# Repeated matmuls into an unused bank in TensorE's gaps of the last group

**Profiler page.** The page is one execution under the profiler, slowest core; times in us unless marked ns, Lnnn a source line. Parts: engine busy times, 40 slices in busy tenths (PEclk is TensorE's granted clock), DMA queues, the critical chain, the costliest instruction groups (busy, mean ns, idle before and its releaser), DMA issues.

```text
span 1533.4 us, 35984 instructions
## 1 busy us (share of the span) xinstructions
PE 1479.2 (96%) x15036; PEld 1120.3 (73%) x15036; DVE 1185.1 (77%) x2635; ACT 997.8 (65%) x1426; POOL 990.8 (65%) x507
## 2 busy tenths in 40 slices
PE   6899999999999999999999999999999999999978
PEld 5577777775668888786567887788566778877745
DVE  5888888846888888864788888884678888887255
ACT  5678888864157788875317888776514877787421
POOL 1589999961058988993008899997102899888400
PEclk9999999999999999999999999999999999999989
DMA  8122232211012222221002222221100122220000
GB/s 274 70 68 75 86 95 63 82 26 46 1 51 64 74 59 59 66 63 59 1 1 71 59 69 61 84 63 30 58 1 25 59 84 65 73 59 14 13 1 13
DMA packets 85235, 87.46 MB, mean 57 GB/s; under 512 B 58704, under 2 KB 76336, under 8 KB 85072
## 3 DMA queue, kind: packets, MB, share of 16 engines
q1 hardware_dynamic: 79504, 79.65, 17.5%
q10 hardware_dynamic: 5568, 5.51, 1.3%
HBM read 70.46 MB, written 1.84 MB: 47 GB/s over the span
## 4 chain that ended last, share of the span: by engine, by line
PE 86%; POOL 4%; DVE 3%; ACT 3%; issue 1%; DMA 1%; SPq 1%; DVEq 0%; ACTq 0%
PE o_ps L1119 28%; PE sc_ps L1096 25%; PE sc_ps L1035 17%; PE a_ps L1070 8%; PE a_ps L1035 4%; POOL p_hl L465 3%; ACT p_f L568 1%; DMA w<-in_wo 1%; PE o_ps L1070 1%; DVE sc_ps L851 1%; PE a_ps L1074 1%; POOL keys L454 1%; POOL keys L458 1%; DVE xn L794 1%; ACT p_hl L563 1%
## 5 line engine op out<-in xcount | busy, mean ns | idle before, releaser
L465 POOL TENSOR_TENSOR p_hl<-p_f,p_hl 125x896 f16<-125x896 f32 x384 | 720.0, 1895 | 366.9 <-ACT p_f L568 366.8
L1119 PEld LDWEIGHTS o_ps<-keys,p_hl 125*128 125x128 f16 x9216 | 532.4, 98 | 72.1 <-POOL p_hl L465 0.6
L1119 PE MATMUL o_ps<-keys,p_hl 125*128 125x129 f16 (+3 forms) x9216 | 562.0, 213 | 0.5 <-POOL p_hl L465 0.5
L1096 PE MATMUL sc_ps<-q_all,keys 128*125 128x448 f16 x2304 | 531.1, 355 | 7.6 <-ACT p_f L568 7.6
L851 DVE SCALAR_TENSOR_TENSOR sc_ps<-sc_ps,mask_c,shift_b 125x896 f32<-125x896 f32 x384 | 444.4, 1158 | 75.5 <-PE sc_ps L1096 64.5
L563 ACT ACTIVATE p_hl<-sc_ps 125x896 f16<-125x896 f32 x384 | 352.3, 917 | 194.9 <-DVE sc_ps L851 190.2
L794 DVE CUSTOM_DVE_ANT_0 xn<-a_ps,mask_b 128x500 f32<-128x500 f32 x609 | 396.2, 673 | 37.7 <-PE a_ps L1070 34.5
L1096 PEld LDWEIGHTS sc_ps<-q_all,keys 128*125 128x125 f16 x2304 | 297.2, 137 | 114.4 <-ACT p_f L568 12.1
L568 ACT ACTIVATE p_f<-sc_ps 125x896 f32<-125x896 f32 x384 | 351.3, 915 | 13.6 <-POOL p_hl L465 13.5
L1070 PE MATMUL a_ps<-keys,q_all 128*128 128x500 f16 x609 | 222.7, 374 | 12.1 <-ACT keys L520 6.6
L690 ACT ACTIVATE p_f<-sc_ps 128x448 f32<-128x448 f32 x56 | 30.5, 544 | 182.4 <-PE sc_ps L1035 182.4
(11 more groups left out here) (136 smaller groups left out, 1247.8 us busy)
## 6 DMA issues: line engine op xcount, KB each, us to landing
ct_f<-in_ctxT SPq DMA_DIRECT2D x32, 750.0 KB, 4.2
c_f<-in_ctx SPq DMA_DIRECT2D x32, 750.0 KB
mask_u<-in_maskT SPq DMA_DIRECT2D x32, 187.5 KB
q_all<-in_wqT SPq DMA_DIRECT2D x4, 512.0 KB, 8.4
w<-in_wo SPq DMA_DIRECT2D x2, 1024.0 KB, 14.0
p_f<-in_x ACTq DMA_DIRECT2D x4, 448.0 KB, 3.6
xg<-in_x ACTq DMA_DIRECT2D x4, 448.0 KB, 3.6
out<-xg ACTq DMA_DIRECT2D x4, 448.0 KB, 3.2
```

Source lines behind the costliest of these rows:

```text
L465: nc.gpsimd.tensor_tensor(p_hl[0:SP, k % NPB, 1, :], p_f[0:SP, k % 2, :], p_hl[0:SP, k % NPB, 0, :], ALU.subtract).then_inc(p_ready, 1)
L1096: mm = nc.tensor.matmul(sc_ps[k % 2][0:SP, a, 0:HALF], ct[u][kp][:, keys_k], q_all[:, b % GB, qp, a * HALF:(a + 1) * HALF], start=n_pass = ...
L1119: mm = nc.tensor.matmul(o_ps[:, bank, at:at + c1 - c0], p[:, t * 128:(t + 1) * 128], cv[u][0:SP, k, c + c0:c + c1], start=k == 0 and t in ...
```

**Old kernel.**

- median of 3 runs: 1536.88 us (1536.01 to 1536.98)
- profiled execution, its own time: 1535.23 us
- its span in the trace: 1533.4 us
- PE (TensorE, matmuls) busy: 1479.2 us (96%)
- DVE (VectorE) busy: 1185.1 us (77%)
- ACT (ScalarE) busy: 997.8 us (65%)
- POOL (GpSimd) busy: 990.8 us (65%)
- chain that ended last, share of PE: 86%

**Task.**

```python
x = x + tanh(g_xattn[0]) * xattn(layernorm(x), ctx_1024, mask, Wq, Wk, Wv, Wo)
x = x + tanh(g_ffn[0]) * ffn(layernorm(x), gate_w, router_bias, W1, W3, W2, sw1, sw3, sw2)

def ffn(x, ...):                       # X: all tokens
    scores = sigmoid(X @ gate_w.T)     # 8 experts
    _, idx = top_k(scores + router_bias, 2)
    w = take_along_axis(scores, idx, axis=1)
    w = w / clip(sum(w, axis=-1), 1e-12)
    gate_full = zeros((T, 8)).at[arange(T)[:, None], idx].set(w)
    y = einsum('eth,ehd->etd', silu(X @ W1[e]) * (X @ W3[e]), W2)
    out = einsum('etd,te->td', y, gate_full)
    return out + (silu(X @ sw1.T) * (X @ sw3.T)) @ sw2.T
```

**Change tried.** In the last group TensorE issues 28 copies of one matmul ahead of the transposes of xn, and 8 copies behind them, ahead of its wait for the split x. Each copy multiplies a 128x128 piece of weights by 448 columns of the queries and writes the second bank of `a_ps`, which nothing reads before it is written anew. The wait for `x2_ready` is left out in that group; the wait for `xn_ready` inside `transpose_x` comes behind it.

```diff
@@ -80,6 +80,7 @@
 N_GATED = -(-E * INTER // 128)
+IDLE_LN, IDLE_X = 28, 8
@@ -1166,6 +1167,11 @@
                 next_turn0 = (g + 1) * GROUP_TURNS
 
+                def idle_matmuls(number):
+
+                    for _ in range(number):
+                        nc.tensor.matmul(a_ps[:, 1, 0:GT], n_hl[0][:, 0, 0:128], q_all[:, :, 0, 0:T], start=True, stop=True)
+
@@ -1202,12 +1208,16 @@
                 if has_next:
                     pe.wait_ge(xt_ready, ln_next * KD + KD)
                     queries(g + 1, range(0, 2))
-                pe.wait_ge(x2_ready, g * NT + NT)
-                if has_next:
+                if has_next:
+                    pe.wait_ge(x2_ready, g * NT + NT)
                     queries(g + 1, range(2, TURN_X_AT))
+                if not has_next:
+                    idle_matmuls(IDLE_LN)
                 transpose_x(ln_own)
                 if has_next:
                     queries(g + 1, range(TURN_X_AT, LOGITS_AT))
+                else:
+                    idle_matmuls(IDLE_X)
                 pe.wait_ge(xt_ready, ln_own * KD + KD)
```

**Estimate beforehand.** The last group's serial path, with TensorE at half clock after idling, was taken to bound the time; 0.4 + 1.5 + 1.7 = 3.6 us saved gave 1533.3 us, range 1532.3 to 1535.3.

**After the run.** Change in run time: -0.16%.

| | before | after |
|---|---|---|
| median of 17 runs | 1536.44 us | 1533.39 us |
| lowest to highest | 1534.82 to 1537.05 | 1531.36 to 1535.23 |
| profiled execution, its own time | 1535.23 us | 1533.07 us |
| its span | 1533.4 us | 1531.3 us |
| mean granted clock of its span | 0.995 | 0.999 |

The ratio of the times is 0.9984, with a 95% interval of 0.9977 to 0.999: 0.16% faster, or 0.0016 x 1536.4 = 2.5 us (1.5 to 3.5 us). The medians lie 3.05 us apart.

What follows compares the result with a forecast made beforehand.

Steps and rivals of the forecast that it cites:

- The mechanism: Last group: TensorE idles 5.84 and 1.85 us, is granted half clock; repeated matmuls in both gaps should hold full clock.
- The terms of the sum: Last group's path at full clock: 0.4 us from transposes, 1.5 from logits, 1.7 behind the logits, 3.6 us in all.
- 0.4 us for the transposes of xn: Eight transposes after the layer norm, 0.93 us instead of 1.73; half lie on the path, gaining 0.4 us.
- 1.5 us for the logits: Logits after the split of x, 1.65 us at full clock instead of 3.15, gaining 1.5 us.
- 1.7 us for the hidden products: From logits to the gates' transposes, 6.55 us before; VectorE's routing gives gates 4.82 us after the logits, gaining 1.7 us.
- The fills: 28 matmuls, 5.1 us, in the first gap and 8, 1.5 us, in the second; both shorter than the gaps, delaying nothing.
- The way to a slower kernel: Clock falls despite filling; 28 matmuls take 10.3 us, end 4.5 us after xn, kernel about 1541.4 us; slower 0.03.
- TensorE should stay at 2.4 GHz: Last group: with both gaps filled, TensorE keeps full clock through transposes, logits and hidden products, on which the 3.6 us rest.
- a partial loss: Losing part of the 3.6 us would leave the gain within 0.2% (3.07 us); same had chance 0.29.

**Why the prediction was right in mechanism, and too sure of the clock.**

**The mechanism was right.** The forecast was that the layer norm and the split leave TensorE idle in the last group, that its clock falls there, and that repeated matmuls keep it up. The main cause of the measured gain is that clock: while VectorE does the layer norm it stood at 0.50 before (window 1462 to 1463 us) and stands at 1.00 after the change, and the serial steps behind it run at 2.4 instead of 1.2 GHz. With the wait for `x2_ready` left out but no repeated matmul issued, the kernel took 1535.94 us against 1536.54 (ratio 0.9998, interval 0.9988 to 1.0007), so the missing wait gave nothing.

**The terms of the sum were right for an execution that keeps its clock.** Forecast were 0.4 us for the transposes of xn, 1.5 us for the logits and 1.7 us for the hidden products, until the routing's gates end the wait: 3.6 us. The traces give 0.38, 1.41 and 1.67 us, with 0.09 and -0.06 us beside them, 3.49 in all. (In the last difference the prediction took off 4.87 us where its rows give 4.82; both come to 1.7.) The last term was capped by VectorE as foreseen: TensorE now waits 0.33 us for the gates.

**The fills were sized right.** The 28 matmuls took 5.46 us of a gap of 5.84, the 8 took 1.68 us of 1.85, and neither delayed anything. The way to a slower kernel that the prediction named, 28 matmuls at half clock and about 1541.4 us, occurred in none of the 17 runs (1535.23 us at most).

**The step that failed was "TensorE should stay at 2.4 GHz", taken for all executions.** In the last group of the profiled one it did. But of the changed kernel's 17 runs only two show a mean granted clock of 1.000 over the span (1531.36 and 1531.66 us); the others show 0.997 to 0.999. Two places lose it. One is the start, which the change doesn't touch: a wait for the output weights, 1.47 us in the profile before and 2.61 us in that after, where the clock then fell to 0.51 and the execution went 1.35 us late into the last group. The kernel before loses there in some executions too: with eight repeated matmuls in that wait it took 1534.76 us instead of 1536.54. The other place is the last group itself, where a loss takes from the change's own gain: with the eight matmuls in the wait at the start, a profile of the changed kernel shows the clock at 1.00 there, but at 0.50 from the end of the logits on, and 1.13 us lost, although both fills ran. With that wait filled in both kernels they lie 2.18 us apart, not 3.5.

The Trainium skill, page "TensorE: Matmul & The Clock Gate", section "Part 1: The HAM clock gate (the "warmup" mystery)", says that the hardware's watch on activity runs freely, not in step with the kernel's start, so that one kernel differs from run to run. By that, equal programs lose differently, and the runs agree: 17 executions of one program lie between clocks of 0.997 and 1.000. They don't show that this is the cause.

**So the time was met, and the forecast of over 0.2% was not.** The forecast was 1533.3 us and a chance of 0.68 for faster by more than 0.2%. The median is 1533.39 us; the ratio is 0.9984 (0.9977 to 0.999), which is 2.5 us, below the 3.07 us of that bound, though the interval of 1.5 to 3.5 us holds it. That the time came out within 0.1 us is luck in part: it was reckoned from 1536.88 us, the median of three runs, where the 17 runs give 1536.44, and the medians lie 3.05 us apart instead of 3.6; the two errors nearly cancel. The range allowed for a partial loss, but the prediction named no cause for one. The steps of the sum are all on the path, and no new wait took back part of them: the shortest runs show the whole gain, 1531.36 us against 1534.82, 3.46 us apart. Where an execution loses the clock behind the logits, about a third of the gain is given back (1.13 of 3.49 us in the profiled case). How often that happens in the changed kernel is not known, since the mean clock of a run doesn't tell the two places apart. With the wait at the start filled, five of its eight runs took 1532.5 to 1533.3 us and three 1531.4 to 1531.6; the one profiled, of 1532.45 us, is the case above. What makes the clock fall there in some executions and not in others stays open: with 30 and 11 matmuls, which left no rest of either gap, two of eight runs still took 1533.0 and 1533.5 us, and with copies between the logits three of ten took 1534.4 us and more where the others took 1533.1 at most. Where these runs lost their time is not shown.

**What to carry to other kernels.**

A serial tail of small steps between engines pays twice for TensorE's idle time: in the wait, and in the slow steps behind it. Compare such a stretch with the same steps where TensorE is kept busy; the difference is what fillers can give back, up to the point where another engine ends the wait. Size them at full clock a little under the gap, and look at the granted clock of many executions rather than of one profile, as a fill that keeps the clock in one execution may lose it in the next.

**What the runs showed of the hardware.**

- The clock fell while TensorE was at dense work. With only the 28 matmuls ahead of the transposes of xn, TensorE idled 2.21 us behind the transposes, ran the logits at full clock for 1.74 us (8 columns each), started the hidden products of 448 columns, and then went to 0.63 in the window 1470 to 1471 us and 0.50 in the next. So a fall can come some 2 us after the last idle stretch has ended; that this gap caused it is not shown, since the clock fell in one execution with that gap filled too.
- No long gap was needed for a fall. With the 28 and the 8 matmuls in place the idle stretches were 0.45 and 0.70 us, with small fp32 transposes and logits between and behind them, and the clock still stood at 0.50 from 1468 to 1471 us in one execution, and at 1.00 in the corresponding steps of another. The Trainium skill, page "TensorE: Matmul & The Clock Gate", section "HAM oscillation — how this bites in real kernels", tells of a clock that falls when waits for DMA part short bursts of matmuls. The start of this kernel shows a fall behind a wait for DMA: to 0.50 or 0.51 behind waits of 2.05, 2.32 and 2.61 us in three profiles, and none behind one of 1.47 us in a fourth. In the last group no DMA was waited for, and the clock fell in a stretch of small matmuls and short waits for other engines; which of these let it go is not shown.
- The scatter of the kernel before was not noise without a source. Its times formed two groups, 17 of 29 runs at 1536.5 us and up and 12 at 1535.6 us at most, with none between, and with eight repeated matmuls in a wait 1430 us ahead of the changed place all ten runs lay at 1535.75 us or below.
